# Dense part of a graph layer: rows scaled by one over the gate's scale, residual added by TensorE, last norm on ScalarE

### What is the reference?

```python
h = maximum(layernorm(x), 0)
# first layer; he = softmax over the edges into a node, of v = edge_attr @ Wv
beta = sigmoid(concatenate([he, h, he - h], axis=-1) @ W_beta)
he = beta * h + (1.0 - beta) * he
out = relu((layernorm_g_b(he)) @ W_ff1) @ W_ff2      # 128 -> 256 -> 128
x = x + layernorm(out + he)
# second layer, where no edge enters: agg = 0, so the result is one row c
x = x + ssp(agg @ w_o1 + b_o1) @ w_o2 + b_o2          # ssp(v) = softplus(v) - log 2
```

### What does the change do?

The rows between the two norms are divided by the gate's scale. ScalarE's norm `d_normed` now makes such rows that one weight `w1_c` (centred, with the bias folded in) serves, and `Relu` needs no bias. TensorE starts each accumulation in `D_O` with a 512-column product of the identity and the clipped rows `d_v`, so that the bank holds the sum with the residual. VectorE only copies the bank out, once a half, and makes a few more 128x8 products for the factors. The last norm is eight ScalarE activations a group in two steps, and the addition of `x + c` a 128x1024 GpSimd operation. `d_v` has four slots instead of two, `d_un` and `d_prod` one. The clearing of the aggregation table goes in pieces of half the size, twice as many to a group.

```diff
-    ZERO_PIECE = 2048
+    ZERO_PIECE = 1024
+    PIECES = 4
...
-        d_v = fsb("d_v", [P, 2, PAIRS * D * 2])
-        d_prod = fsb("d_prod", [P, 2, PAIRS * D * 2])
-        d_un = fsb("d_un", [P, 2, TD, D])
+        d_v = fsb("d_v", [P, U, PAIRS * D * 2])
+        d_prod = fsb("d_prod", [P, PAIRS * D * 2])
+        d_un = fsb("d_un", [P, TD, D])
...
+                def d_sum(a):
+
+                    k = a.slot(U)
+                    held(pool, pool_passed, d_yn_done, a.done())
+                    held(pool, pool_passed, d_xc_done, a.done())
+                    pool.tensor_tensor(d_out[:, k], d_out[:, k], d_xc[:, k].rearrange("p (j d) -> p j d", j=TD), ALU.add)\
+                        .then_inc(d_out_done, 1)
+
                 walk(pool, GROUPS, [(EACH, 2, d_base), (SPARSE, 1, f_gathers((0, 1, 2, 3))), (SPARSE, 2, f_gathers((4, 5, 6, 7))),
-                                    (EACH, 0, d_products)], (1, 5), ROUND)
+                                    (EACH, 5, d_sum), (EACH, 0, d_products)], (1, 5), ROUND)
...
+                dve.memset(n_mean[:], -1.0 / D)
+                dve.tensor_scalar(b_mean[:], b_col[:, 0:1].to_broadcast([P, P]), 1.0 / D, None, ALU.mult)
...
+                dve.tensor_tensor(w1_c[:], bank[:, 2, 0:F], w1_g[:], ALU.add)
...
-                    after(dve, d_un_done, a.done(2))
-                    dve.tensor_tensor(by_pair(d_v[:, s]), by_pair(d_x[:, k]), stat_of_pairs(d_xbn[:, s], 1), ALU.max).then_inc(d_v_done, 1)
+                    after(dve, d_o_done[1], a.done(U))
+                    dve.tensor_tensor(by_pair(d_v[:, k]), by_pair(d_x[:, k]), stat_of_pairs(d_xbn[:, s], 1), ALU.max).then_inc(d_v_done, 1)
...
-                    dve.tensor_tensor(d_scale[:, s], d_beta[:, s], d_rstd[:, s], ALU.mult).then_inc(d_scale_done, 1)
+                    dve.tensor_tensor(d_scale[:, k], d_beta[:, s], d_rstd[:, s], ALU.mult).then_inc(d_scale_done, 1)
+                    dve.tensor_tensor(d_inv[:, s], d_exp1[:, s], d_rootx[:, s], ALU.mult).then_inc(d_inv_done, 1)
...
-                    dve.tensor_tensor(d_t[:, s], d_scale[:, s], d_rinv[:, s], ALU.mult).then_inc(d_t_done, 1)
-                    dve.wait_ge(d_t_done, a.done())
-                    dve.scalar_tensor_tensor(d_nmt[:, s], stat(d_vbn[:, s], 1), -1.0, d_t[:, s], ALU.mult, ALU.mult).then_inc(d_nmt_done, 1)
-
-                def d_residual(e):
+                    dve.tensor_tensor(d_mr[:, s], stat(d_vbn[:, s], 1), d_rinv[:, s], ALU.mult).then_inc(d_mr_done, 1)
+                    dve.wait_ge(d_mr_done, a.done())
+                    dve.wait_ge(d_inv_done, a.done())
+                    dve.tensor_tensor(d_shift_u[:, s], d_inv[:, s], d_mr[:, s], ALU.subtract).then_inc(d_shift_u_done, 1)
+
+                def d_sums(e):
                     def step(a):
 
                         s = a.slot(2)
                         dve.wait_ge(d_o_done[e], a.done())
-                        after(dve, d_out_done, a.done(2))
-                        for j in range(e * T, (e + 1) * T):
-                            last = dve.scalar_tensor_tensor(node(d_y[:, s], j), d_un[:, s, j], d_root[:, a.slot(U), j:j + 1],
-                                                            tiles(D_O)[:, j - e * T], ALU.mult, ALU.add)
-                        last.then_inc(d_y_done[e], 1)
+                        after(dve, d_yn_done, a.done(2))
+                        dve.tensor_copy(half_by_node(d_y[:, s], e), bank[:, D_O].rearrange("p (q t d) -> p q t d", q=PAIRS // 2, t=2))\
+                           .then_inc(d_y_done[e], 1)
                     return step
 
                 def d_stats_of_y(a):
                         last = dve.bn_stats(d_ybn[:, s, q * 6:(q + 1) * 6], d_y[:, s, q * 2 * D:(q + 1) * 2 * D])
                     last.then_inc(d_ybn_done, 1)
 
-                def d_result(a):
-
-                    s, k = a.slot(2), a.slot(U)
+                def d_spread_of_y(a):
+
+                    s = a.slot(2)
+                    dve.wait_ge(d_ybn_done, a.done())
+                    dve.tensor_tensor(d_yvar[:, s], d_scale2[:, a.slot(U)], stat(d_ybn[:, s], 2), ALU.mult).then_inc(d_yvar_done, 1)
+
+                def d_shift_of_y(a):
+
+                    s = a.slot(2)
                     dve.wait_ge(d_rstdy_done, a.done())
-                    dve.wait_ge(d_xc_done, a.done())
-                    after(dve, d_stored[k], a.landed(U))
-                    for j in range(TD):
-                        last = dve.scalar_tensor_tensor(d_out[:, k, j], node(d_y[:, s], j), d_rstdy[:, a.slot(U), j:j + 1],
-                                                        d_xc[:, k, j * D:(j + 1) * D], ALU.mult, ALU.add)
-                    last.then_inc(d_out_done, 1)
-
-                walk(dve, GROUPS, [(EACH, 5, d_result), (SPARSE, 9, f_sums), (SPARSE, 8, f_divisors), (SPARSE, 7, f_flags),
-                                   (EACH, 1, d_dots), (SPARSE, 7, f_maxima), (SPARSE, 6, f_products), (EACH, 3, d_residual(0)),
-                                   (EACH, 1, d_gates), (EACH, 0, d_stats), (EACH, 3, d_residual(1)), (EACH, 1, d_shift),
-                                   (SPARSE, 7, f_denominators), (SPARSE, 4, f_shift), (EACH, 0, d_clipped), (EACH, 3, d_stats_of_y),
-                                   (SPARSE, 3, f_stats)], (1, 5, 2 * T), ROUND)
+                    after(dve, d_yn_done, a.done(2))
+                    dve.tensor_tensor(d_ry[:, s], d_scale[:, a.slot(U)], d_rstdy[:, s], ALU.mult).then_inc(d_ry_done, 1)
+                    dve.wait_ge(d_ry_done, a.done())
+                    dve.scalar_tensor_tensor(d_shift_y[:, s], stat(d_ybn[:, s], 1), -1.0, d_ry[:, s], ALU.mult, ALU.mult)\
+                       .then_inc(d_shift_y_done, 1)
+
+                walk(dve, GROUPS, [(SPARSE, 9, f_sums), (SPARSE, 8, f_divisors), (SPARSE, 7, f_flags),
+                                   (EACH, 1, d_dots), (EACH, 4, d_shift_of_y), (SPARSE, 7, f_maxima), (SPARSE, 6, f_products),
+                                   (EACH, 3, d_sums(0)), (EACH, 1, d_gates), (EACH, 0, d_stats), (EACH, 3, d_sums(1)),
+                                   (EACH, 1, d_shift), (SPARSE, 7, f_denominators), (SPARSE, 4, f_shift), (EACH, 0, d_clipped),
+                                   (EACH, 3, d_stats_of_y), (EACH, 3, d_spread_of_y), (SPARSE, 3, f_stats)], (1, 5, 2 * T), ROUND)
...
+                    act.activation(d_rootx[:, s], d_lnx[:, s], ACT.Exp, scale=0.5)
...
-                    act.activation(d_root[:, a.slot(U)], d_ln[:, s], ACT.Exp, scale=0.5)
...
-                    act.wait_ge(d_nmt_done, a.done())
-                    after(act, d_y_done[1], a.done(2))
+                    act.wait_ge(d_shift_u_done, a.done())
+                    after(act, d_tr_done[1], a.done(1))
                     for j in range(TD):
-                        last = act.activation(d_un[:, s, j], node(d_v[:, s], j), ACT.Identity, bias=d_nmt[:, s, j:j + 1],
-                                              scale=d_t[:, s, j:j + 1])
+                        last = act.activation(d_un[:, j], node(d_v[:, a.slot(U)], j), ACT.Identity, bias=d_shift_u[:, s, j:j + 1],
+                                              scale=d_rinv[:, s, j:j + 1])
...
-                            last = act.activation(d_rz[:, e * H2 + h], bank[:, D_Z + h], ACT.Relu, bias=z_bias[:, h:h + 1])
+                            last = act.activation(d_rz[:, e * H2 + h], bank[:, D_Z + h], ACT.Relu)
...
-                    act.wait_ge(d_ybn_done, a.done())
-                    act.activation(d_lny[:, s], stat(d_ybn[:, s], 2), ACT.Ln, scale=1.0 / D, bias=eps_col[:, 0:1]).then_inc(d_lny_done, 1)
+                    act.wait_ge(d_yvar_done, a.done())
+                    act.activation(d_lny[:, s], d_yvar[:, s], ACT.Ln, scale=1.0 / D, bias=eps_col[:, 0:1]).then_inc(d_lny_done, 1)
                     act.wait_ge(d_lny_done, a.done())
-                    after(act, d_out_done, a.done(U))
-                    act.activation(d_rstdy[:, a.slot(U)], d_lny[:, s], ACT.Exp, scale=-0.5).then_inc(d_rstdy_done, 1)
+                    act.activation(d_rstdy[:, s], d_lny[:, s], ACT.Exp, scale=-0.5).then_inc(d_rstdy_done, 1)
+
+                def d_last_norm(e):
+                    def step(a):
+                        s, k = a.slot(2), a.slot(U)
+                        act.wait_ge(d_shift_y_done, a.done())
+                        after(act, d_stored[k], a.landed(U))
+                        for j in range(e * T, (e + 1) * T):
+                            last = act.activation(d_out[:, k, j], node(d_y[:, s], j), ACT.Identity, bias=d_shift_y[:, s, j:j + 1],
+                                                  scale=d_ry[:, s, j:j + 1])
+                        if e == HALVES - 1:
+                            last.then_inc(d_yn_done, 1)
+                    return step
 
                 walk(act, GROUPS, [(EACH, 0, zero_piece), (SPARSE, 6, f_keys), (EACH, 2, d_transposed(0)), (EACH, 1, d_exps),
```

(56 more changed lines are left out.)

### Where does the old version spend its time?

How to read it: one execution, slowest core, us unless ns; L and a number is a source line. 1 busy time by engine, 2 the same in 40 slices (tenths; PEclk the granted TensorE clock), 3 DMA queues, 4 the chain that set the end, 5 groups by cost and what they waited for, 6 DMA issues and landing times. The chain is left out here.

```text
span 4022.9 us, 50869 instructions
## 1 busy us (share of the span) xinstructions
PE 2822.4 (70%) x11374; PEld 1908.1 (47%) x11374; DVE 2913.5 (72%) x9378; ACT 2000.7 (50%) x5100; POOL 2138.4 (53%) x1733
## 2 busy tenths in 40 slices
PE   5777777777776777777756888888888885444343
PEld 3444444444444444444424766666777664222221
DVE  6999998899988989899957788777777772111111
ACT  4655655565555555555625555555555552222221
POOL 5444434344433434343403666666666666888887
PEclk8888887888878888788866666666666665555555
DMA  6522222222222222222212333233333322333333
GB/s 232 201 97 85 84 83 78 82 90 82 84 75 82 87 72 82 89 82 79 70 57 56 62 68 61 60 60 60 60 60 60 60 37 19 31 31 31 31 31 29
DMA packets 232537, 289.46 MB, mean 72 GB/s; under 512 B 119233, under 2 KB 145656, under 8 KB 229158
## 3 DMA queue, kind: packets, MB, share of 16 engines
q1 hardware_dynamic: 147078, 198.64, 16.1%
q0 software_dynamic: 81536, 62.76, 11.1%
q10 hardware_dynamic: 3744, 26.36, 1.7%
HBM read 153.61 MB, written 135.74 MB: 72 GB/s over the span
## 5 line engine op out<-in xcount | busy, mean ns | idle before, releaser
L453 POOL DMA_INDIRECT room<-in_x_dram,room x392 | 412.5, 1052 | 415.2 <-issue 281.0
L553 POOL TENSOR_TENSOR room<-room,wb_row 128x1024 f32<-128x1024 f32 x98 | 195.0, 1990 | 757.4 <-DVE room L683 757.4
L961 PE MATMUL bank<-w_c,room 128*128 128x128 f32 x3136 | 525.8, 338 | 80.9 <-DVE room L732 80.9
L961 PEld LDWEIGHTS bank<-w_c,room 128*128 128x128 f32 x3136 | 506.8, 253 | 91.3 <-issue 91.3
L948 PE MATMUL bank<-room,w_g 128*128 128x512 f32 x784 | 455.0, 709 | 65.3 <-ACT room L858 64.5
L866 ACT ACTIVATE room<-bank,z_bias 128x512 f32<-128x512 f32 x392 | 246.2, 679 | 420.4 <-PE bank L948 420.4
L936 PE MATMUL bank<-ident,room 128*128 128x128 f32 x784 | 156.6, 333 | 328.3 <-ACT room L850 328.3
L1131 POOL DMA_INDIRECT agg<-room x196 | 311.6, 1590 | 67.1 <-issue 58.9
L1519 PE MATMUL bank<-room 128*128 128x64 f32 (+1 forms) x1568 | 344.4, 392 | 0.0
L1153 POOL DMA_INDIRECT out_dram<-room x196 | 307.6, 1569 | 66.6 <-issue 58.9
L936 PEld LDWEIGHTS bank<-ident,room 128*128 128x128 f32 x784 | 104.2, 166 | 476.3 <-ACT room L850 389.0
(11 more groups left out here) (193 smaller groups left out, 6618.1 us busy)
## 6 DMA issues: line engine op xcount, KB each, us to landing
room<-in_x_pairs_dram SPq DMA_DIRECT2D x98, 512.0 KB, 4.1
out_dram<-room SPq DMA_DIRECT2D x98, 512.0 KB, 2.9
agg<-zeros ACTq DMA_DIRECT2D x25, 1024.0 KB
room<-in_dst_row_dram SPq DMA_DIRECT2D x49, 256.5 KB
room<-in_attrT_dram SPq DMA_DIRECT2D x49, 256.0 KB
xd_dram<-room SPq DMA_DIRECT2D x49, 256.0 KB, 3.1
q_dram<-room SPq DMA_DIRECT2D x49, 256.0 KB, 3.5
room<-q_dram SPq DMA_DIRECT2D x49, 256.0 KB
```

Of the source, the lines that this page charges most:

```text
L453: pool.indirect_dma_start(to, None, dram, bass.IndirectOffsetOnAxis(ap=index, axis=0), bounds_check=last_row, oob_is_err=False).then_inc(s ...
L961: last = pe.matmul(tiles(D_O)[:, j], d_rz[:, e * H2 + h, j * P:(j + 1) * P], w2_c[:, h], start=(h == 0), stop=(h == H2 - 1))
```

### What were the times without the change?

| what | value |
|---|---|
| median of three runs | 4018.09 us |
| profiled execution: its own time, span | 4024.72 us, 4022.9 us |
| busy over the span: TensorE, VectorE, ScalarE, GpSimd | 70%, 72%, 50%, 53% |
| busy in 1000 to 1900 us, all of it first block: TensorE, VectorE, ScalarE, GpSimd | 663.46, 810.96, 510.07, 361.96 us |
| granted TensorE clock in that stretch | 0.83 |
| busy in 2200 to 3200 us (second block): TensorE, VectorE | 858.47, 771.25 us |

### What was predicted before the run?

TensorE's in-order list was taken to pace each group: +2.3 us of products less 1.7 us of waits, over 98 groups, gives +59 us. The likeliest case was put at 4018 + 37 = 4055 us, range 3900 to 4140 us.

### What happened to the run time?

Run time went up by 6.4%.

The changed kernel took 4274.09 us (median of four runs, 4262.91 to 4292.2) against 4019.65 us before: ratio 1.0637, 95% interval 1.0589 to 1.0685. It is 254 us slower, where 4055 us (3900 to 4140 us) was forecast. The direction was right, the size was not.

The account below looks back on a forecast made before the run.

Parts of the forecast that it names:

- the sum: Per group on TensorE's chain: +2.3 - 1.7 = +0.6 us, times 98 groups = +59 us.
- VectorE is relieved of 5.3 us a group and gets about 2 us back: VectorE's list: bank copies and small products replace removed work, freeing 3.3 us a group, most of it off TensorE's chain.
- The two waits of TensorE on VectorE, 1.7 us a group, can go.: TensorE's waits for the residual out of the bank and for the edge products vanish, 1.7 us a group less.
- Two identity products add 2.3 us, on the chain.: TensorE's in-order list: two added 512-column products lengthen each group by 2.3 us.
- Most of the last norm fits in ScalarE's waits.: ScalarE: eight new activations, 3.2 us a group, mostly fit in its 4.5 us wait for the up products.
- the lateness that was feared: ScalarE on edge groups: part of the new activations makes the second half's rows late; no size given.
- VectorE really paces the groups: Rival: VectorE's dots and gates pace groups; 1.5 us a group net gained, about 3870 us; faster by over 0.5%: 0.32.

### Why was the prediction right in direction and wrong in size?

**The main cause.** Adding x + c to the normed rows on GpSimd costs about 240 of the 254 us. Beside this 128x1024 addition of two tiles in SBUF (2.36 us) VectorE's products of two tiles in SBUF stand still to its end, however small they are: a 128x8 product took 3.09 us instead of 0.17. With the addition cut to 8 columns the kernel took 4033.84 us instead of 4274.09; with fills of the same length in its place, which read nothing, 4042.97 us. In the changed kernel the product for the last norm stood still so in 32 of 80 groups, and VectorE's product of the edge part, for which TensorE waits, began 0.1 to 0.2 us behind it.

By the Trainium skill, "SBUF — State Buffer", section "Who interferes with whom", a VectorE instruction with two SBUF inputs contends with a GpSimd instruction that reads SBUF and not with one that only writes it; the ports that they share are an exclusive lock. By that rule, this case's traces agree on both sides: up to 3.10 us beside the addition, at most 0.17 us for the same product where the fills stand in its place. The section also says that issue order decides who blocks. The records don't show that here: in all 32 groups the product is recorded as starting 0.58 to 0.71 us ahead of the addition, and it is the product that stood still, while the addition took 2.35 to 2.36 us, no longer than elsewhere (up to 2.39). Whether GpSimd takes the ports ahead of its recorded start, or order doesn't decide, the trace can't tell.

**The step that failed: GpSimd's addition stands in no term of the sum.** The prediction counted new work by its length alone: "VectorE is relieved of 5.3 us a group and gets about 2 us back", and the addition, on an engine with idle time, was put at nothing. What it does to VectorE was left out, and it made the outcome. VectorE's busy time didn't fall: 19.04 us a group before, 19.21 after. Of that, 1.9 us are standstills beside the added operation: of the factor of the last norm `d_ry`, the gate's `d_scale` and `d_uvar`, and the edge part's `f_rlast` (1.17 + 0.39 + 0.15 + 0.19, each line's time above its own undisturbed duration, over 80 groups); with the short addition VectorE was busy 17.38 us. A further 1.7 us a group is `d_yvar`, a new 128x8 product that comes every time while the old addition of x and c runs. The kernel before had such a standstill too: once in two groups an instruction of the last norm took 1.8 us longer, 0.92 us a group; but there the next work of VectorE for which TensorE waits came over 10 us later.

**"The two waits of TensorE on VectorE, 1.7 us a group, can go."** These are the waits for the emptied bank and for the edge product. They can: with the short addition 0.3 us is left, (19.9 + 4.6) / 82. In the changed kernel (109.3 + 2.5) / 73 = 1.5 us stayed, since the factor of the last norm stands in VectorE's list ahead of the edge product.

**"Two identity products add 2.3 us, on the chain."** Mis-sized, though TensorE's busy time rose by just that, 15.48 to 17.77 us. With the short addition and all products the busy time is 16.40 us: 1.37 us of the rise is the same matmuls taking longer, at a lower granted clock (0.84 of full speed on average against 0.88). The time that they cost was 34 to 106 us, 0.35 to 1.1 us a group, and not 225: added to the kernel before, such products cost 106 us (0.87 us busy a group); taken from the changed kernel, 40 us; taken from it with the short addition, 34 us. The group of 23.38 us against 20.82 with the short addition splits in two: 1.37 us of slower TensorE work and 1.19 us of TensorE idle (5.61 against 4.42), the latter about what the wait for the edge product had more (1.50 against 0.24 us).

**"Most of the last norm fits in ScalarE's waits."** Not shown false: ScalarE got 2.7 us a group busier, and with a last norm 1.56 us shorter the kernel was not faster but 48 us slower, for a reason that stays open. But the lateness that was feared is there. TensorE's wait for ScalarE's copy of the transposes, 0.6 us a group before, was 1.1 in the changed kernel, and 2.1 where both the identity products and the addition were out: there it took back nearly all that the waits on VectorE had given. The sum held no number for it; from +59 us the prediction even went down to +37 without a row for the step.

**"VectorE really paces the groups": the other side.** No run bears it out: without the addition and without the products, VectorE 1.67 us a group less busy, the kernel took 3999.57 us, 24 us less than before. A group took 0.61 us less there, which would be 60 us over 98 groups; the first ten groups alone took 21 us longer. How fast it would be without ScalarE's later copies wasn't tried.

That the direction came out right is largely luck: the forecast of +37 us came from the identity products, and most of the 254 us from the addition, which the forecast didn't price.

### What carries over to other kernels?

Before an elementwise operation of two SBUF tiles goes to GpSimd, look in the trace at which two-input SBUF operations of VectorE run then, and at what stands behind them in its list: their own length says nothing of the standstill, which here was 2.9 us for an 8-column product. Compare the mean of small groups with the shortest time of that shape anywhere in the trace, not of that line alone: from 200 to 1900 us the 128x8 products of one line never took under 1.6 us, since each stood still. A mean of 1.3 us where 0.17 is possible is a standstill, not work. And when a stage's TensorE has idle time and its granted clock moves, a change of its busy time isn't the price of the instructions that were added.
